# Native first chunks, an earlier first tile and low products one chunk later in a split-precision graph layer

### Which function is being tuned?

```
h   = relu(layernorm(x))                 # x is 8192 x 128, eps 1e-5, no gain, no bias
agg = adj @ h                            # adj is 8192 x 8192, fp32
out = x + h @ W_self.T + agg @ W_neigh.T + b     # W is 128 x 256, W_self its left half
```

### What was edited?

- The load of x's first group is split: tile 0 alone, the first half of chunk 0, the other three tiles, the second half of chunk 0.
- Chunks 0 and 1 are both native in full, all eight matmuls with the fp32 tile 0; the fp32r split begins with chunk 2 and tile 1. Tile 0 is normalised on VectorE, by `normalise_first`, apart from the root.
- The twelve warming matmuls on a zeroed buffer give way to three fp32 ones (512, 512 and 128 columns) on a constant.
- The roots take the variance itself, with scale 4 and bias 4 eps; `add_eps` is gone and `invert` has one operation less. Roots stand two chunks behind the last moments of their group.
- For chunks 16 to 63 the a_lo products are issued behind the next chunk's a_hi products. A cast now waits for the a_hi products of chunk c-3 (`high_used`) and for its subtraction, no longer for all its products.
- The store of the norms stands after the load of chunk 123 (was 122), and the wait for it with the first row's load after that of chunk 127 (was 122 too).

```
--- before.py
+++ after.py
@@ -46,27 +46,30 @@
 BATCHES = [(0, 1), (1, PER)] + [(a, a + PER) for a in range(PER, TILES, PER)]
 
 
-X_AT = {2: 1, 8: 2, 16: 3} | {8 * g - 12: g for g in range(4, GROUPS)}
-GATHER = {8: (8, 10), 9: (10, 11), 10: (11, 12), 14: (12, 13), 16: (13, 14), 17: (14, 16)}
+X_AT = {2: 1, 8: 2, 17: 3} | {8 * g - 12: g for g in range(4, GROUPS)}
+GATHER = {8: (8, 11), 9: (11, 12), 16: (12, 13), 17: (13, 14), 18: (14, 16)}
 GATHER.update({2 * a - 12 + 2 * n: (a + n, a + n + 1) for a in range(4 * PER, TILES, PER) for n in range(PER)})
-EPS_AT = {2: 4, 3: 10, 4: 17} | {i: 2 * BATCHES[i][0] - 6 for i in range(5, len(BATCHES))}
-INVERT_AT = {2: 5, 3: 12, 4: 19} | {i: 2 * BATCHES[i][0] - 5 for i in range(5, len(BATCHES))}
-
-PARTS = [(0, 1), (1, 2), (2, 4)] + [(a, a + PER) for a in range(PER, TILES, PER)]
+INVERT_AT = {i: 2 * BATCHES[i][0] - 4 for i in range(3, len(BATCHES))}
+
+PARTS = [(a, a + PER) for a in range(0, TILES, PER)]
 AHEAD = 2 * PER
 
-NORMAL_AT = {t: 2 * a - 2 if t < a + PER // 2 else 2 * a - 1 for a, b in PARTS[3:] for t in range(a, b)}
-
-NORMS_AT = 122
+NORMAL_AT = {4: 2, 5: 4, 6: 6, 7: 7, 8: 13, 9: 14, 10: 14, 11: 15}
+NORMAL_AT.update({a + n: 2 * a - 2 + n // 2 for a in range(3 * PER, TILES, PER) for n in range(PER)})
+
+NORMS_AT = 123
+ROW_AT = 127
 CONSTS_AT = 60
 
-WHOLE = ((0, PER), (2, PER))
+WHOLE = 2
 HALVED = 17
 
+DEFERRED = range(16, 64)
+
 
 def pieces(c):
 
-    return () if c == 0 else ((0, 2),) if c == 1 else ((0, 2), (2, 4)) if c < HALVED else ((0, 4),)
+    return () if c < WHOLE else ((0, 2), (2, 4)) if c < HALVED else ((0, 4),)
 
 
 def count(c, last=PER):
...
@@ -175,7 +182,7 @@
                 sp.dma_start(base[:, g * PER:(g + 1) * PER, :], x[:, g * PER:(g + 1) * PER, :]).then_inc(x_loaded[g], 16)
 
             def load_chunk(c):
-                if RAW <= c < RAW + len(WHOLE):
+                if RAW <= c < RAW + WHOLE:
 
                     sp.wait_ge(chunk_used, c - RAW + 1)
                 elif c > RAW:
@@ -194,8 +201,12 @@
                     sp.wait_ge(rows_ready, q - 1)
                 sp.dma_start(row[:, q % 2, :, :], norms[:, q * BANK:(q + 1) * BANK].unsqueeze(0)).then_inc(row_loaded[q % 2], 16)
 
-            load_x(0)
-            for c in range(CHUNKS):
+            half = PER // 2 * BANK
+            sp.dma_start(base[:, 0:1, :], x[:, 0:1, :]).then_inc(x_first, 16)
+            sp.dma_start(raw[:, 0, 0:half], adj[0, :, 0:half]).then_inc(half_loaded, 16)
+            sp.dma_start(base[:, 1:PER, :], x[:, 1:PER, :]).then_inc(x_loaded[0], 16)
+            sp.dma_start(raw[:, 0, half:CHUNK], adj[0, :, half:CHUNK]).then_inc(raw_loaded[0], 16)
+            for c in range(1, CHUNKS):
                 if c in X_AT:
                     load_x(X_AT[c])
                 load_chunk(c)
@@ -207,6 +218,7 @@
                     sp.wait_ge(norm_ready, len(BATCHES))
                     for n, place in enumerate((rstd, shift)):
                         sp.dma_start(norms[n, :].rearrange("(p t) -> p t", p=P), place[:]).then_inc(norms_stored, 16)
+                if c == ROW_AT:
                     sp.wait_ge(norms_stored, 2 * 16)
                     load_row(0)
                 for q in range(GROUPS):
@@ -242,39 +254,36 @@
             def cast(c, first, last):
                 part = slice(first * BANK, last * BANK)
                 act.wait_ge(raw_loaded[c % RAW], loads(c))
-                if c >= HI:
-                    act.wait_ge(chunk_used, c - HI + 1)
+                if c >= WHOLE + HI:
+
+                    act.wait_ge(high_used, c - HI - WHOLE + 1)
+                    act.wait_ge(lo_ready, count(c - HI))
                 nc.scalar.copy(a_hi[:, c % HI, part], raw[:, c % RAW, part]).then_inc(hi_ready, 1)
 
             def root(i):
                 a, b = BATCHES[i]
-                act.wait_ge(var_ready, i + 1)
-                nc.scalar.activation(std[:, a:b], var_eps[:, a:b], ACT.Sqrt).then_inc(std_ready, 1)
+                act.wait_ge(mean_var_ready, b)
+                nc.scalar.activation(std[:, a:b], mean_var[:, a:b, 1], ACT.Sqrt, bias=four_eps[:], scale=4.0).then_inc(std_ready, 1)
 
             def normal(place, t):
                 return nc.scalar.activation(place, base[:, t, :], ACT.Relu, bias=shift[:, t:t + 1],
                                             scale=rstd[:, t:t + 1])
 
-            def high_of(t):
-                act.wait_ge(norm_ready, t + 1)
-                normal(h_hi[:, t, :], t).then_inc(h_hi_ready, 1)
-
-            def full_of(t):
-                act.wait_ge(norm_ready, t + 1)
-                normal(h[:, t, :], t).then_inc(h_ready, 1)
-
-            def normalise(t, k):
+            def normalise(t):
+                k = t // PER
                 a, b = PARTS[k]
-                if t == a:
-                    act.wait_ge(norm_ready, 1 + [n for n, (first, last) in enumerate(BATCHES) if first <= a < last][0])
+                if t == max(a, 1):
+
+                    act.wait_ge(norm_ready, k + 2)
                     if b > AHEAD:
 
-                        act.wait_ge(h_lo_ready, sum(last <= b - AHEAD for _, last in PARTS))
+                        act.wait_ge(h_lo_ready, k - 1)
                 mm = normal(h[:, t % AHEAD, :], t)
                 if t == b - 1:
                     mm.then_inc(h_ready, 1)
+                    act.wait_ge(first_ready, 1)
                     act.wait_ge(h_ready, k + 1)
-                    nc.scalar.copy(h_hi[:, a:b, :], h[:, a % AHEAD:a % AHEAD + b - a, :]).then_inc(h_hi_ready, 1)
+                    nc.scalar.copy(h_hi[:, a:b, :], h[:, a % AHEAD:a % AHEAD + PER, :]).then_inc(h_hi_ready, 1)
 
             def bring_sum(q):
                 act.wait_ge(chunk_used, summed(q))
@@ -288,25 +297,21 @@
                     act.wait_ge(projected, q)
                 nc.scalar.activation(ht_hi[:], scaled, ACT.Relu).then_inc(ht_hi_ready, 1)
 
+            act.wait_ge(four_eps_ready, 1)
             root(0)
-            full_of(0)
-            high_of(0)
             root(1)
-            high_of(1)
-            full_of(1)
-            cast(1, 0, 2)
-            normalise(2, 2)
-            normalise(3, 2)
+            for t in range(1, PER):
+                normalise(t)
+            root(2)
             for c in range(2, CHUNKS):
                 for first, last in pieces(c):
                     cast(c, first, last)
-                for i in range(2, len(BATCHES)):
+                for i in range(3, len(BATCHES)):
                     if c == INVERT_AT[i]:
                         root(i)
-                for k, (a, b) in enumerate(PARTS):
-                    for t in range(a, b):
-                        if c == NORMAL_AT.get(t):
-                            normalise(t, k)
+                for t in range(PER, TILES):
+                    if c == NORMAL_AT[t]:
+                        normalise(t)
                 if c == 80:
                     act.wait_ge(consts_loaded, 3 * 16)
                     nc.scalar.copy(w_hi[:], w[:]).then_inc(w_hi_ready, 1)
@@ -323,16 +328,13 @@
 
         @block.vector
         def _(dve):
-            nc.vector.memset(a_lo[:, 1, 0:BANK].bitcast(F32), 0.0).then_inc(zeros_ready, 1)
+            nc.vector.memset(four_eps[:], 4.0 * EPS).then_inc(four_eps_ready, 1)
 
             def low(c, first, last):
                 part = slice(first * BANK, last * BANK)
 
                 dve.wait_ge(hi_ready, count(c, last))
-                if c == 1:
-
-                    dve.wait_ge(warmed, 1)
-                elif c >= LO:
+                if c >= WHOLE + LO:
                     dve.wait_ge(chunk_used, c - LO + 1)
                 nc.vector.tensor_tensor(a_lo[:, c % LO, part], raw[:, c % RAW, part], a_hi[:, c % HI, part].bitcast(F32),
                                         ALU.subtract).then_inc(lo_ready, 1)
@@ -346,25 +348,39 @@
                     stats = nc.vector.bn_aggr(mean_var[:, t, :], moments[:, t, :])
                 stats.then_inc(mean_var_ready, b - a)
 
-            def add_eps(i):
+            def normalise_first():
+
+                v, y, s, u = var_eps[:], guess[:, 0:1], scratch[:, 0:1], h[:, AHEAD - 1, :]
+                dve.wait_ge(mean_var_ready, 1)
+                nc.vector.tensor_scalar(v, mean_var[:, 0:1, 1], EPS, 4.0, ALU.add, ALU.mult).then_inc(first_step, 1)
+                nc.vector.tensor_scalar(u, base[:, 0, :], mean_var[:, 0, 0:1], 0.0, ALU.subtract, ALU.max).then_inc(first_step, 1)
+                dve.wait_ge(std_ready, 1)
+                nc.vector.reciprocal(y, std[:, 0:1]).then_inc(first_step, 1)
+                dve.wait_ge(first_step, 3)
+                nc.vector.scalar_tensor_tensor(out=s, in0=v, scalar=y, in1=y, op0=ALU.mult, op1=ALU.mult).then_inc(first_step, 1)
+                dve.wait_ge(first_step, 4)
+                nc.vector.scalar_tensor_tensor(out=rstd[:, 0:1], in0=s, scalar=3.0, in1=y, op0=ALU.subtract,
+                                               op1=ALU.mult, reverse0=True).then_inc(first_step, 1)
```

(125 more changed lines are left out.)

### What does the profiler show before the change?

One profiled execution on the slowest core, in us unless ns is written; L12 is line 12 of the kernel. 1 busy time (PEld: TensorE's weight loads), 2 busy tenths in 40 slices (PEclk: granted clock), 3 DMA queues, 4 the chain that ended last, 5 costly groups with the idle time before them and its releaser, 6 DMA issues.

```text
span 730.2 us, 8421 instructions
## 1 busy us (share of the span) xinstructions
PE 725.9 (99%) x3178; PEld 597.8 (82%) x3178; DVE 675.5 (93%) x600; ACT 542.5 (74%) x404; POOL 56.9 (8%) x35
## 2 busy tenths in 40 slices
PE   9999999999999999999999999999999999999998
PEld 6888888888888888888888888888888888888886
DVE  6999999999999999998999999999999999999995
ACT  6888878788877888877777676677666766677763
POOL 0000000000000000001010220112202122012200
PEclk9999999999999999999999999999999999999999
DMA  9999999999999999997999999999999999999991
GB/s 370 420 418 422 420 419 401 394 393 410 384 416 402 393 399 384 400 402 313 422 418 395 403 386 387 379 392 392 383 383 385 396 364 404 380 389 386 386 388 63
DMA packets 43784, 281.83 MB, mean 386 GB/s; under 512 B 5376, under 2 KB 5888, under 8 KB 10976
## 3 DMA queue, kind: packets, MB, share of 16 engines
q1 hardware_dynamic: 42544, 277.37, 95.9%
q0 software_dynamic: 1200, 3.93, 1.3%
HBM read 277.02 MB, written 4.26 MB: 385 GB/s over the span
## 4 chain that ended last, share of the span: by engine, by line
PE 98%; DVE 1%; issue 1%; DVEq 0%
PE bank L489 31%; PE bank L477 31%; PE bank L481 31%; PE bank L525 1%; PE bank L468 1%; DVE a_lo L337 1%; PE bank L519 0%; PE bank L502 0%; PE bank L518 0%; PE bank L501 0%; PE bank L517 0%; PE bank L500 0%; DVE strip_sb L458 0%; DVE base L396 0%; DVE base L391 0%
## 5 line engine op out<-in xcount | busy, mean ns | idle before, releaser
L337 DVE TENSOR_TENSOR a_lo<-raw,a_hi 128x2048 fp32r<-128x2048 f32 (+1 forms) x270 | 587.8, 2190 | 38.7 <-PE bank L489 33.0
L247 ACT CAST a_hi<-raw 128x2048 fp32r<-128x2048 f32 (+1 forms) x270 | 488.8, 1816 | 159.6 <-PE bank L489 132.7
L477 PE MATMUL bank<-a_hi,h_hi 128*128 128x512 f32 x1018 | 275.1, 389 | 0.0
L481 PE MATMUL bank<-a_hi,h_lo 128*128 128x512 f32 x1018 | 274.6, 389 | 0.0
L489 PE MATMUL bank<-a_lo,h_hi 128*128 128x512 f32 x1018 | 272.9, 390 | 0.1
L489 PEld LDWEIGHTS bank<-a_lo,h_hi 128*128 128x128 f32 x1018 | 190.9, 188 | 40.9 <-DVE a_lo L337 1.0
L477 PEld LDWEIGHTS bank<-a_hi,h_hi 128*128 128x128 f32 x1018 | 191.1, 188 | 40.1 <-issue 0.5
L481 PEld LDWEIGHTS bank<-a_hi,h_lo 128*128 128x128 f32 x1018 | 191.1, 188 | 39.8
L231 POOL PARTITION_BROADCAST base<-base x16 | 48.2, 3013 | 447.2 <-DMA base<-norms 335.9
L255 ACT ACTIVATE h<-base,shift,rstd 128x128 f32<-128x128 f32 x64 | 28.1, 485 | 1.0 <-DVE shift L368 1.0
L238 POOL DMA_DIRECT2D out<-strip_sb x15 | 8.5, 566 | 199.6 <-DVE strip_sb L409 199.6
(11 more groups left out here) (42 smaller groups left out, 104.9 us busy)
## 6 DMA issues: line engine op xcount, KB each, us to landing
raw<-adj_in SPq DMA_DIRECT2D x256, 1024.0 KB, 7.3
base<-x_in SPq DMA_DIRECT2D x16, 256.0 KB, 7.7
strip_sb<-x_t_in SPq DMA_DIRECT2D x16, 256.0 KB, 7.1
out<-strip_sb POOLq DMA_DIRECT2D x15, 256.0 KB, 7.0
base<-norms SPq DMA_DIRECT2D x16, 4.0 KB
out<-strip_sb SPq DMA_DIRECT2D x2, 128.0 KB, 1.7
w<-w_t_in SPq DMA_DIRECT2D x2, 64.0 KB, 6.4
norms<-rstd SPq DMA_DIRECT2D x1, 32.0 KB, 5.9
```

The source lines that it names most:

```text
L247: nc.scalar.copy(a_hi[:, c % HI, part], raw[:, c % RAW, part]).then_inc(hi_ready, 1)
L337: nc.vector.tensor_tensor(a_lo[:, c % LO, part], raw[:, c % RAW, part], a_hi[:, c % HI, part].bitcast(F32), ALU.subtract).then_inc(lo_read ...
L477: nc.tensor.matmul(bank[:], h_hi[:, tile, :], a_hi[:, c % HI, n * BANK:(n + 1) * BANK], start=start, stop=False)
L481: nc.tensor.matmul(bank[:], h_lo[:, tile, :], a_hi[:, c % HI, n * BANK:(n + 1) * BANK], start=False, stop=False)
```

### What were the times without the change?

| | before |
|---|---|
| median of 3 runs | 732.89 us (732.79 to 733.45) |
| the profiled execution's own time | 732.2 us |
| its span | 730.2 us |
| TensorE matmuls busy | 725.9 us (99%) |
| VectorE busy | 675.5 us (93%) |
| ScalarE busy | 542.5 us (74%) |
| HBM traffic | 385 GB/s over the span |
| chain that ended last | PE 98%, DVE 1%, issue 1% |

### What was predicted before the run?

TensorE was taken to bound the kernel almost throughout. From 732.89 us, 0.5 (opening), 0.25 and 0.28 (two late a_lo groups) came off and 0.1 (end of deferring) was added: 732.0 us, range 731.3 to 732.9.

### Faster or slower?

The edit cost 0.78% of the run time.

The changed kernel takes 738.75 us (738.06 to 738.83, 4 runs) against 733.15 us for the kernel before in the same sessions (732.79 to 733.45): a ratio of 1.0078, 95% interval 1.0066 to 1.009. It is 5.6 us slower where 1.1 us less was forecast. One execution of a later kernel (plain loads, old warming, no deferral) took 2,624.65 us, with every matmul slow, and is left out.

What follows compares the result with a forecast made beforehand.

Steps and rivals of the forecast that it cites:

- deferral was to cover the late a_lo products at 59 us: Middle: the first of two late a_lo groups, 1.16 us instead of 0.91 us, is covered by deferring, giving 0.25 us.
- to cost 0.1 us where it ends, at chunk 64: End of deferring: a_lo of chunk 64 is wanted one block sooner, charged at 0.1 us.
- the opening loses 2.2 us instead of gaining 0.5 us: Opening: tile 0 ready 2 us sooner, but chunk 2's transfer keeps most of that back; a gain of 0.5 us taken.
- the same bytes were to stand ahead of chunk 2: Opening: chunk 2's cast still begins at 11.84 us, released by its transfer; its last products end near 15.8 us, not 16.45.
- the strongest way to the slower side: Opening: shorter warming leaves TensorE at 1.2 GHz through native chunks, ending near 19 us; about 735 us, chance of slower 0.07.
- tile 0 would be ready near 4.8 us: Opening: tile 0 ready 2 us sooner than today's first native matmuls, which stand behind warming until 6.93 us.
- a chunk of split products is 2.72 us: Whole kernel: four split matmuls take 0.91 us, a chunk of twelve 2.72 us, with TensorE almost throughout the chain.
- a fully native chunk costs more TensorE time than a split one: Opening, chunk 1: fully native costs about 0.4 us more than half-split, from 3.5 us a native chunk against 2.72 us.
- moving the wait for the norms' store off the load queue gains: Middle: the second late a_lo group follows a 6.1 us load queue standstill; moving that wait should give 0.28 us.

Runs made afterwards that it cites:

- plain loads: Changed kernel with the opening loads of the kernel before (x group 0 whole, then chunk 0 whole), all else kept: 737.90 us, ratio 1.0064.
- old warming: Changed kernel with the kernel before's twelve warming matmuls on a zeroed buffer, split loads and all else kept: 738.38 us, ratio 1.0075.
- chunk 0 whole: Changed kernel with twelve warming matmuls, no deferred chunks, chunk 0 in one load between x's tile 0 and other three tiles: 733.10 us, ratio 1.0001.

### Why was the prediction wrong?

The prediction was 732.0 us (731.3 to 732.9), 1.1 us faster than 733.15; the kernel takes 738.75 us, 5.6 us slower.

**Main cause: with the a_lo products deferred, TensorE waits for h_lo at every new group of tiles.** h_lo is the low part of four normalised tiles, made by VectorE between its subtractions. Six times between 75 and 189 us, at the first chunk of a new group, the first a_hi product stands still for 0.6 to 0.7 us and the next ones are a little late too; the lag behind the kernel before grows by 4.8 us from 52 to 195 us. With deferral alone taken out the kernel took 734.12 us instead of 738.75, 4.6 us less. The mechanism by numbers at one such place, chunk 40: with no deferral h_lo is ready 2.13 us before it is wanted. Deferral moves both sides. TensorE reaches the new group one block of four products (0.91 us) sooner, since the a_lo products of the last chunk come after it and not before it. And the subtraction of chunk 36, the last one ahead of h_lo that has to wait for its buffer, starts two blocks (1.81 us) later, since the a_lo products that free that buffer come behind another chunk's a_hi products. From there VectorE works without a gap over 0.04 us for 11.2 us, so h_lo is late by the whole shift: 2.13 - 0.91 - 1.81 = -0.59 us, and with 0.10 us from the end of h_lo to the first product this is the 0.68 us that the starts of the matmuls show. With the six group ends within the deferred stretch left in direct order and the other 42 chunks deferred, the kernel took 735.10 us: most of the loss hangs on this one ordering. In the traces 3.2 of 5.2 us between 52 and 195 us go with it and 2.0 us stay.

A second part of the change may have a share in this. The Newton steps of a group (0.85 us) stood ahead of chunk 36's subtraction in the kernel before and stand behind it now. With no deferral this costs h_lo nothing (2.13 us in hand against 2.2 us). In the deferring kernel VectorE is idle for 0.43 us just ahead of that subtraction, and the steps in their old place would have filled this; by these rows h_lo would be ready some 0.5 us sooner, an estimate. Deferral with the old place of the Newton steps was not run, so it is shown that deferral is needed for the loss, not that it would bring all of it alone.

The step that failed: deferral was to cover the late a_lo products at 59 us, a gain of 0.25 us, and to cost 0.1 us where it ends, at chunk 64. That counted what deferral gives to the a_lo products and asked only at its end who might be late. It never asked what stands behind the subtractions in VectorE's program. VectorE was 97% busy there (48.65 of 50 us from 50 to 100 us in the kernel before), so it had almost no idle time to take up a later start. Nor did the 0.25 us arrive: with 0.9 us added to its reading at 72 us, as the order of products was changed, the lag is 2.2 us both at 52 and at 72 us. The kernel with no deferral does catch up 0.34 us there, in a profile in which it is 2.9 us late from the opening, and in the deferring kernel TensorE comes too early to the cast of chunk 17 at 55.97 us. With an opening nearly on time and no deferral the a_lo products near 68 us were late again. Whether deferral gains anything at 59 us by itself stays open.

**Second cause: the opening loses 2.2 us instead of gaining 0.5 us, and for two reasons, each enough alone.** The first: the same bytes were to stand ahead of chunk 2, so that its cast would begin at 11.84 us as before. The cast began at 14.44 us, because the bytes moved at half the rate. From 2.0 to 5.5 us the core took in 181 GB/s, where the kernel before took in 370. With chunk 0 loaded whole, tile 0 of x still ahead of it, the rate was 310 GB/s and the cast began at 12.39 us. The Trainium skill, DMA: Bandwidth & Descriptors, Bandwidth, advises batching transfers to 1 MiB or more for 75% of peak; the direction agrees with the 512 KB halves here. The size of the loss is this case's own.

The other reason was named as the strongest way to the slower side, and set aside with the words that any clock rise by 8 us hides behind chunk 2's transfer. The rise came at 10.25 us, where the trace's clock record begins: native records are 0.85 us apart until then, TensorE's level of 1.2 GHz, and 0.43 us after it, that of 2.4 GHz. TensorE had been busy from 0.77 to 4.95 us on the shorter warming and idle for 1.2 us before the first native product. The rise came at 9.16 to 12.62 us in the profiles of the four kernels with the short warming and at 4.71 to 7.26 us in those of three with the old one. Which of its length, its kind of matmul and the pause behind it matters was not tried. The Trainium skill, TensorE: Matmul & The Clock Gate, What's actually happening, says that the default state is throttled and that activity releases it; the two spacings agree. In the changed kernel this hid behind the slow transfers, and with plain loads it did not: there chunk 2 began at 14.84 us, when the native products ended. Plain loads alone left an opening lag of 1.72 us (737.90 us in all), the old twelve warming matmuls alone 1.78 us (738.38 us); with the old warming and chunk 0 whole it was 0.23 us. In medians, both together and no deferral took 732.48 us against 734.12 us for no deferral alone, 1.64 us less.

The forecast that tile 0 would be ready near 4.8 us failed too, without a price in the changed kernel, where the first native product waited longer for its chunk. Tile 0 was normalised at 5.67 us, because ScalarE's table load of 1.28 us now waits with its first function for the moments of tile 0 (3.11 us) and no longer runs beside the transfers. The Trainium skill, ScalarE: Activation LUTs, What ACT_TABLE_LOAD costs, has 1283 ns for the load itself; the trace agrees.

What held: a chunk of split products is 2.72 us and TensorE sets the pace; a fully native chunk costs more TensorE time than a split one (eight records of 0.43 us, 3.4 us, at the higher clock); and moving the wait for the norms' store off the load queue gains, 0.39 us between 352 and 381 us against 0.28 us forecast, read from the traces, as no run undid it alone. With loads, warming and direct order put back, the rest of the change (native chunks, new normalisation, moved norms wait) takes 732.48 us beside 732.97 us, ratio 0.9995 (0.9985 to 1.0004), no difference that can be told.

Open: why halves of a chunk load so slowly. That halving is what does it is shown; whether by the packet size, by the address pattern (4 KB of every 8 KB row) or by the number of transfers in flight was not tried.

### What carries over to other kernels?

When a consumer's order is changed, list everything that the producing engine has in program order between the pieces it makes, and work out slack for each of them: here a_lo gained slack and h_lo, behind it in the same queue, lost 2.72 us of the 2.13 us it had. An engine that is busy 97% of the time has little idle time in which to catch up a later start. In an opening, check transfer rate, clock level and table loads each by themselves, as several limits of equal height hide one another and a cure for one shows little. And splitting the first transfer to start sooner can delay all that follows.

### What did the runs show of the hardware that was not expected?

Mean packet time by packet size among those that began from 2.5 to 5.5 us on the load queue, worked out from the traces:

```
before              2048 B  84 ns    8192 B 338 ns
changed             1536 B 136 ns    4096 B 266 ns
old warming         1536 B 149 ns    4096 B 290 ns
chunk 0 whole       1536 B  65 ns    8192 B 324 ns
```

The halved chunk's packets carry half the bytes in about four fifths of the time, and the 1536-byte packets of x between them take twice as long as beside a whole chunk. The stores of the strips, of 4096-byte packets too but on another queue and towards HBM, take 159 ns each, so not every packet of that size is slow.

TensorE ran natively at 1.2 GHz until about 10.3 us although its clock column read 1.00 from the start; the trace's clock record only begins at 10.25 us. The twelve old warming matmuls did not fix the moment of the rise either. With split loads they ran from 1.45 to 5.99 us, the clock rose at 4.71 us, and after a pause of 0.2 us the native records came 0.43 us apart, but for the first. In the kernel before, all twelve were 0.43 us apart (0.23 us is what such a matmul takes at the higher level), and the clock rose only at 7.26 us, during the first native record.
